# The last first-layer feed-forward matmul as a step of its own, ScalarE's transfers issued by SyncE, and a later slot for the second group-norm scale

## The diff under test

It does four things. `fc1` keeps three of its four matmuls; the fourth, which waits for the first Gelu because it writes to the bank that this Gelu reads, becomes `fc1_last` at slot 23. The second layer `fc2` moves from slot 24 to slot 26. The three transfers that ScalarE issued (`load_x`, `shift`, `bc_store`) are issued by SyncE, between its loads of B and C, at slots given by the `S_` constants; the wait of `bc_store` for the products is dropped, since SyncE's own loads before it have waited for them, and the store of the output is issued one group later. The second group-norm scale `norm_scale(u + 1, 1)` moves from slot 29 to 30, and with it ScalarE's steps that are placed relative to it.

```diff
--- before.py
+++ after.py
@@ -34,12 +34,13 @@
 LEAD_DRV, LEAD_EXP, LAG = 1, 6, 4
 DBANKS, DU_BANK, Y_BANK, W_BANK, V_BANK = 3, 3, 4, 5, 7
 
-F_Z, F_ZC, F_CONV, F_SILU, F_BC, F_BCC, F_STORE, F_DT, F_ABS, F_E, F_LN = 0, 1, 2, 7, 8, 9, 10, 10, 11, 12, 13
+F_Z, F_ZC, F_CONV, F_SILU, F_BC, F_BCC, F_DT, F_ABS, F_E, F_LN = 0, 1, 2, 7, 8, 9, 10, 11, 12, 13
 F_X1, F_X2, F_DTS = 12, 15, 18
 B_YZ, B_OUTP, B_YMC, B_YVAR, B_YRSTD, B_YN = LAG + 1, 9, 10, 11, 13, 19
-B_FC1, B_GELU, B_FC2, B_XI, B_XK = 20, 22, 24, 28, 29
-U_LOADX, U_HAT, U_MEAN, U_CEN, U_SQ, U_VAR, U_RSTD, U_XG, U_XN, U_SHIFT = 0, 3, 4, 5, 6, 7, 8, 12, 14, 15
-U_XG1, U_WOUT, U_FIN, U_RES = 29, 29, 31, 1
+B_FC1, B_GELU, B_FC1L, B_FC2, B_XI, B_XK = 20, 22, 23, 26, 28, 29
+U_HAT, U_MEAN, U_CEN, U_SQ, U_VAR, U_RSTD, U_XG, U_XN = 3, 4, 5, 6, 7, 8, 12, 14
+U_XG1, U_WOUT, U_FIN, U_RES = 30, 29, 31, 1
+S_LOADX, S_STORE, S_SHIFT = 0, 22, (28, 40)
 
 
 def exists(u):
@@ -307,24 +308,63 @@
                 sp.dma_start(outv[bass.ds(b, 1), :, :, bass.ds(t * T, T)].rearrange("b p j t -> p b j t"),
                              fin[:, :, :].rearrange("p (a j) t -> p a j t", a=1)).then_inc(u_out, 16)
 
+            def load_x(u):
+                wait(sp, u_xg, NJ * u)
+                sp.sem_inc(q_turn, 1)
+                sp.dma_start(xl[:, :].rearrange("p (a j t) -> p a j t", a=1, j=NJ),
+                              x1s[bass.ds(u, 1)].rearrange("u p j t -> p u j t")).then_inc(u_xl, 16)
+
+            def shift(u, j):
+
+                sp.wait_ge(u_xn, u * NJ + (j + 1))
+                for c in range(2):
+                    own, other = slice(c * DM, c * DM + DM), slice((1 - c) * DM, (1 - c) * DM + DM)
+                    sp.dma_start(xn[other, j, c, 1:3 + T], xn[own, j, c, 0:2 + T]).then_inc(u_shift[j], 16)
+
+            def bc_store(u, j):
+
+                s = 2 * u + j
+                sp.wait_ge(p_bcc, s + 1)
+                sp.dma_start(bcd[j].rearrange("c w n t -> (c w n) t"), bct[:, :]).then_inc(p_bcst, 16)
+
             whole = 2 * NQ // RGRP
             late = whole * 3 // 4
 
+            def beside(u, g):
+
+                slot = g * RGRP
+                if exists(u + 1):
+                    if slot == S_LOADX:
+                        load_x(u + 1)
+                    for j in range(NJ):
+                        if slot == S_SHIFT[j]:
+                            shift(u + 1, j)
+                for j in range(2):
+                    fu, fj = next_of(u, j)
+                    if slot == j * NQ + S_STORE and exists(fu):
+                        bc_store(fu, fj)
+
             def turn(b, t, v):
                 load_res(v)
-                for g in range(late):
+                for g in range(whole):
                     load_bc(v + 1, g)
-                store_out(b, t, v)
-                for g in range(late, whole):
-                    load_bc(v + 1, g)
-
+                    beside(v + 1, g)
+                    if g == late:
+                        store_out(b, t, v)
+
+            load_x(0)
+            shift(0, 0)
+            bc_store(0, 0)
+            shift(0, 1)
             for g in range(whole):
                 load_bc(0, g)
+                beside(0, g)
             with sp.Fori(0, NB - 1) as b:
                 with sp.Fori(0, UPB) as t:
                     turn(b, t, sp.snap(b * UPB + t))
-            with sp.Fori(0, UPB - 1) as t:
+            with sp.Fori(0, UPB - 2) as t:
                 turn(NB - 1, t, sp.snap(t + (NB - 1) * UPB))
+            turn(NB - 1, UPB - 2, NU - 2)
             load_res(NU - 1)
             store_out(NB - 1, UPB - 1, NU - 1)
             sp.wait_ge(u_out, 16 * (NU + 1))
@@ -469,11 +509,6 @@
             act.wait_ge(s_c, 1)
             act.preload_act_table_set(EXP_LN)
 
-            def load_x(u):
-                wait(act, u_xg, NJ * u)
-                act.dma_start(xl[:, :].rearrange("p (a j t) -> p a j t", a=1, j=NJ),
-                              x1s[bass.ds(u, 1)].rearrange("u p j t -> p u j t")).then_inc(u_xl, 16)
-
             def norm_hat(u):
                 act.wait_ge(u_xl, 16 * (u + 1))
                 for j in range(NJ):
@@ -512,13 +547,6 @@
                     ins = act.activation(xn[rows, j, c, 3:], xhat[rows, j, :], ACT.Identity, bias=c_bn[rows, j:j + 1])
                 ins.then_inc(u_xn, 1)
 
-            def shift(u, j):
-
-                act.wait_ge(u_xn, u * NJ + (j + 1))
-                for c in range(2):
-                    own, other = slice(c * DM, c * DM + DM), slice((1 - c) * DM, (1 - c) * DM + DM)
-                    act.dma_start(xn[other, j, c, 1:3 + T], xn[own, j, c, 0:2 + T]).then_inc(u_shift[j], 16)
-
             W2 = PS[:, W_BANK:W_BANK + 2, :].rearrange("p a t -> p (a t)")
 
             def z_copy(u, j):
@@ -563,13 +591,6 @@
                 act.wait_ge(p_bc, s + 1)
                 wait(act, p_bcst, 16 * s)
                 act.activation(bct[:, :], PS[0:2 * 2 * NS, W_BANK, :], ACT.Copy).then_inc(p_bcc, 1)
-
-            def bc_store(u, j):
-
-                s = 2 * u + j
-                act.wait_ge(p_bcc, s + 1)
-                wait(act, q_prod, NQ * (s - 1))
-                act.dma_start(bcd[j].rearrange("c w n t -> (c w n) t"), bct[:, :]).then_inc(p_bcst, 16)
 
             def y_copy(u, j):
                 act.wait_ge(p_op, 2 * u + j + 1)
@@ -629,7 +650,7 @@
                             decays(u + du, q)
                         if exists(fu):
                             for step, at in ((z_copy, F_ZC), (silus, F_SILU), (dt_abs, F_ABS), (dt_exp, F_E),
-                                             (dt_log, F_LN), (bc_copy, F_BCC), (bc_store, F_STORE)):
+                                             (dt_log, F_LN), (bc_copy, F_BCC)):
                                 if s == at:
                                     step(fu, fj)
                         if exists(bu):
@@ -637,15 +658,13 @@
                                 if s == at:
                                     step(bu, bj)
                         if j == 0 and exists(u + 1):
-                            for step, at in ((load_x, U_LOADX), (norm_hat, U_HAT), (norm_sq, U_SQ), (norm_rstd, U_RSTD)):
+                            for step, at in ((norm_hat, U_HAT), (norm_sq, U_SQ), (norm_rstd, U_RSTD)):
                                 if s == at:
                                     step(u + 1)
                             if s == U_XN - 1:
                                 history(u + 1, 0)
                             if s == U_XN:
                                 norm_out(u + 1, 0)
-                            if s == U_SHIFT:
-                                shift(u + 1, 0)
                         if s == B_XK and exists(fu):
                             skip_path(fu, fj)
                         if j == 0:
@@ -653,8 +672,6 @@
                                 history(u + 1, 1)
                             if s == U_XG1 + 1 and exists(u + 1):
                                 norm_out(u + 1, 1)
-                            if s == U_XG1 + 2 and exists(u + 1):
-                                shift(u + 1, 1)
                             if s == U_FIN and exists(u - 1):
                                 final(u - 1)
 
@@ -794,13 +811,15 @@
                     pe.wait_ge(u_fin, u)
                 else:
                     pe.wait_ge(p_ab, s + 3)
-                for h, c, dst in ((0, 0, W[0]), (0, 1, W[1]), (1, 0, V), (1, 1, W[0])):
-                    if h * c:
-                        pe.wait_ge(p_g1, s + 1)
+                for h, c, dst in ((0, 0, W[0]), (0, 1, W[1]), (1, 0, V)):
                     ins = pe.matmul(dst, wfc1[c * DM:(c + 1) * DM, h * P:(h + 1) * P], yn[c * DM:(c + 1) * DM, :],
                                     start=True, stop=True)
                     if c:
                         ins.then_inc(p_f1, 1)
+
+            def fc1_last(u, j):
+                pe.wait_ge(p_g1, 2 * u + j + 1)
+                pe.matmul(W[0], wfc1[DM:P, P:2 * P], yn[DM:P, :], start=True, stop=True).then_inc(p_f1, 1)
 
             def fc2(u, j):
                 pe.wait_ge(p_gel, 2 * u + j + 1)
@@ -848,7 +867,7 @@
                                 if s == F_CONV + c:
                                     conv(fu, fj, c)
                         if exists(bu):
-                            for step, at in ((out_proj, B_OUTP), (y_var, B_YVAR), (fc1, B_FC1), (fc2, B_FC2)):
+                            for step, at in ((out_proj, B_OUTP), (y_var, B_YVAR), (fc1, B_FC1), (fc1_last, B_FC1L), (fc2, B_FC2)):
                                 if s == at:
                                     step(bu, bj)
                         if j == 0:
```

## The computation

```python
x_norm = layernorm(x_flat, g_norm, b_norm)
xs = (the four 64-channel chunks of x_norm)            # (16, L, 64), L = 16384
xz = xs @ W_in.T;  xc, z = xz[..., :128], xz[..., 128:]
xc = silu(causal_conv_of_4_taps(xc) + b_conv)
x_dbl = xc @ W_xproj.T                                  # dt part, B (16), C (16)
dt = softplus(x_dbl[..., :4] @ W_dt.T + b_dt)
a, bx = exp(dt * A), dt * B * xc                        # 16 states for each of 128 channels
h_t = a_t * h_(t-1) + bx_t;  y_t = sum_n h_t[n] * C_t[n]
ym = ((y + xc * D_par) * silu(z)) @ W_outp.T
yn = layernorm(ym, g_norm1, b_norm1)
yn = gelu(yn @ W_fc1.T + b_fc1) @ W_fc2.T + b_fc2
ym = yn + skip_scale * xs
out = x + silu(batchnorm(ym.as_image @ W_out.T))
```

## Where the time went without the edit

| what | value |
|---|---|
| time, median of 3 runs | 18101.67 us (18082.38 to 18108.58) |
| the profiled execution: its own time | 18081.22 us |
| its span | 18079.6 us |
| VectorE (DVE) busy | 17290.4 us, 96% |
| TensorE (PE) busy | 14730.2 us, 81% |
| GpSimd (POOL) busy | 13384.5 us, 74% |
| ScalarE (ACT) busy | 12172.7 us, 67% |
| mean granted clock of TensorE | 0.896 of full speed |
| scan L1093, 8192 times | 1275 ns each |
| drive L1084, 8192 times | 681 ns each |

### Its profile

How to read it: one execution, slowest core, us unless ns; L and a number is a source line. 1 busy time by engine, 2 the same in 40 slices (tenths; PEclk the granted TensorE clock), 3 DMA queues, 4 the chain that set the end, 5 groups by cost and what they waited for, 6 DMA issues and landing times.

```text
span 18079.6 us, 195402 instructions
## 1 busy us (share of the span) xinstructions
PE 14730.2 (81%) x32306; PEld 5519.8 (31%) x32306; DVE 17290.4 (96%) x19618; ACT 12172.7 (67%) x16084; POOL 13384.5 (74%) x14289
## 2 busy tenths in 40 slices
PE   1777888888888888888888888888888888888888
PEld 0332333333333333333333333333333333333332
DVE  8888999999999999999999999999999999999999
ACT  0113777777777777777777777777777777777776
POOL 0002888888888888888888888888888888888887
PEclk9898888898889888888888889888888888899988
DMA  4324888888888888888888888888888888888887
GB/s 173 113 109 153 281 282 278 282 280 283 280 283 282 282 282 281 279 279 280 280 281 280 283 278 284 278 282 282 281 280 281 282 281 280 279 284 283 285 277 259
DMA packets 1353745, 4807.92 MB, mean 266 GB/s; under 512 B 157016, under 2 KB 157536, under 8 KB 1337312
## 3 DMA queue, kind: packets, MB, share of 16 engines
q1 hardware_dynamic: 1256416, 4572.24, 74.7%
q10 hardware_dynamic: 79872, 168.09, 2.9%
q0 software_dynamic: 17408, 67.11, 1.0%
HBM read 4571.69 MB, written 167.77 MB: 262 GB/s over the span
## 4 chain that ended last, share of the span: by engine, by line
DVE 26%; issue 24%; ACT 21%; PE 16%; POOL 10%; DVEq 1%; ACTq 1%; DMA 1%; POOLq 0%; SPq 0%
DVE arena L1093 14%; ACT arena L619 8%; PE PS L829 7%; POOL arena L383 7%; DVE arena L1022 4%; DVE PS L1084 3%; PE PS L817 2%; PE PS L800 2%; POOL rlu L389 2%; PE PS L826 2%; ACT wlog L559 2%; PE PS L809 1%; ACT vab L557 1%; ACT L589 1%; ACT arena L589 1%
## 5 line engine op out<-in xcount | busy, mean ns | idle before, releaser
L383 POOL TENSOR_TENSOR arena<-arena 128x512 f32<-128x512 f32 x8192 | 10509.8, 1289 | 1343.3 <-DVE arena L1093 920.3
L1093 DVE TENSOR_TENSOR_SCAN arena<-arena,init,PS 128x512 f32<-128x512 f32 x8192 | 10446.4, 1275 | 0.2
L829 PE MATMUL PS<-arena,ident 128*128 128x512 f32 x16384 | 8185.1, 633 | 581.5 <-POOL arena L383 581.4
L619 ACT ACTIVATE arena<-dt,aneg 128x512 f32<-128x512 f32 x8192 | 5489.8, 713 | 1242.0 <-DVE arena L1093 1146.2
L1084 DVE TENSOR_TENSOR PS<-arena,PS 128x512 f32<-128x512 f32 x8192 | 5580.8, 681 | 114.6 <-DVE PS L1060 105.4
L829 PEld LDWEIGHTS PS<-arena,ident 128*128 128x128 f32 x16384 | 3172.1, 202 | 5507.5 <-issue 3740.5
L800 PE MATMUL PS<-yn,wfc 64*128 64x512 f32 x2048 | 1328.8, 975 | 1543.4 <-ACT arena L589 865.9
L377 POOL TENSOR_TENSOR init<-arena,keepc 128x2 f32<-128x2 f32 x4096 | 915.3, 223 | 1132.9 <-DVE arena L1093 1128.9
L356 POOL DMA_DIRECT2D x_scratch<-arena x64 | 48.4, 756 | 1577.1 <-DVEq L1026 1542.9
L716 PE MATMUL PS<-arena,dgw 128*128 128x512 f32 x2048 | 936.9, 618 | 316.6 <-DVE dgw L1008 169.7
L826 PE MATMUL PS<-xc,dgd 128*128 128x512 f32 x1024 | 896.5, 972 | 364.8 <-DVE yz L1101 364.8
(11 more groups left out here) (152 smaller groups left out, 13246.3 us busy)
## 6 DMA issues: line engine op xcount, KB each, us to landing
arena<-bc_scratch SPq DMA_DIRECT2D x8192, 512.0 KB, 5.0
xn<-xn ACTq DMA_DIRECT2D x512, 128.5 KB, 4.0
arena<-in_x SPq DMA_DIRECT2D x64, 1024.0 KB, 4.7
x_scratch<-arena POOLq DMA_DIRECT2D x64, 1024.0 KB, 4.6
xl<-x_scratch ACTq DMA_DIRECT2D x128, 512.0 KB, 7.1
arena<-x_scratch SPq DMA_DIRECT2D x128, 512.0 KB, 5.6
out_y<-fin SPq DMA_DIRECT2D x128, 512.0 KB, 6.0
arena<-in_x SPq DMA_DIRECT2D x48, 1152.0 KB, 5.0
```

What stands on the lines that cost most here:

```text
L383: pool.tensor_tensor(prod[:, r, :], hst[:, r, :], crep[:, q % RING, :], ALU.mult).then_inc(q_prod, 1)
L619: act.activation(decay[:, q % DEEP, :], dt[:, j, c * T:(c + 1) * T], ACT.Exp, scale=aneg[:, n:n + 1]).then_inc(q_exp, 1)
L829: pe.matmul(PS[:, Y_BANK, :], ident[:, :], prod[:, q % DEEP, :], start=False, stop=(n == NS - 1), skip_group_check=True).then_inc(q_sum, 1)
L1093: dve.tensor_tensor_scan(hst[:, q % DEEP, :], decay[:, q % DEEP, :], PS[:, drive_bank(q), :], init[:, q:q + 1], ALU.mult, ALU.add).then_in ...
```

## Timing with the edit

New time over old: 0.9888, so faster.

| | before | changed kernel |
|---|---|---|
| time, median | 18104.42 us (18082.38 to 18108.58, 4 runs) | 17896.36 us (17890.46 to 17908.17, 4 runs) |
| ratio, with its 95% interval | | 0.9888 (0.9871 to 0.9905) |
| span of the profiled execution | 18079.6 us | 17906.5 us |
| VectorE busy | 17290.4 us | 17362.2 us |
| mean granted clock of TensorE | 0.896 | 0.916 |

The changed kernel is 208 us faster, 1.1%. The ratios with their intervals are taken over all the fast runs, and so can differ a little from the quotient of two medians.

What follows compares the result with a forecast made beforehand. The prediction took VectorE to bound the long stage, with TensorE's order deciding its stall at the add. Saving 1.9 us times 127 units, 240 us, with transfers and scale at nothing, gave 17860 us, range 17735 to 18080.

Steps and rivals of the forecast that it cites:

- The bound and the place of the wait: Long stage: VectorE busy 96% of the span, its one sizeable wait the add after the feed-forward block, 338.7 us in 121 times.
- How much of the stall stays: VectorE's add after the feed-forward block: about 0.9 us of stall per unit left, 1.9 us times 127 units saved, 240 us.
- The bounds of 0 to 2.5 us for each half: TensorE behind the gate: 10.3 us at the faster pace to 14.9 at the slower, against the 12.4 us VectorE allows.
- The reason given for the faster pace: TensorE's sums: with the long idle time gone, mostly 0.91 us a sum in the first half, a mixture with 1.26 in the second.
- The transfers and the later slot of the scale: Transfers moved off ScalarE and the scale moved from slot 29 to 30: priced at nothing.
- touches no wait of VectorE: Claim that moving the transfers off ScalarE and the scale to slot 30 affects no VectorE wait; priced at nothing.

## Afterwards

### Why the prediction was nearly right in its sum, and where its steps missed

**The cause.** VectorE is the bound of the long stage, and its one long pause was the add after the feed-forward block, 2.81 us in each of the 128 units of 512 pixels. TensorE, which runs its own list in order, had stood still for 6.17 us in front of the last first-layer matmul, waiting for ScalarE's Gelu. Only afterwards did it do L826 (the matmul with D, which waits for VectorE's product `yz`, called the gate here) and five sums (the matmuls that add GpSimd's products into PSUM), which were ready. Taking that one matmul out and putting it behind L826 and four sums is the whole gain. With it made a step of its own at slot 23 instead of 20 (a unit has 64 slots), and everything else as before, the kernel took 17877.98 us against 18103.24 us; the full change took 17896.36 us against 18104.42 us; the transfers alone, moved to SyncE, gave 18092.34 us against 18096.16 us.

**The bound and the place of the wait** were read rightly: the wait at the add fell from 338.7 to 43.9 us in the steady stretch (from 2500 us to 200 us before the end).

**How much of the stall stays** was mis-sized. The forecast was that 0.9 us a unit remains and 1.9 us is saved; 0.37 us remained and 2.44 us was saved. The bounds of 0 to 2.5 us for each half, from TensorE's pace behind the gate, held: in the unit looked at, 11.7 us in one half (no stall) and 13.2 us in the other (0.82 us), where VectorE allows 12.4; the longest wait at the add in the steady stretch was 0.9 us.

**The reason given for the faster pace** of the sums was that the long idle time is gone. The pace came much as forecast in this unit (four sums in 4.07 us in the first half, in 5.56 us in the second, the last three in 2.84 us in both), but the reason failed: TensorE's granted clock fell all the same. Stretches of the same halves of the changed kernel (stretch, length, busy time of PE, PEld, DVE, ACT, POOL, then PEclk, DMA share, GB/s):

```profile
9054.00:9057.00 3.00, 1.05 (x2) 0.22 (x2) 3.00 (x5) 2.92 (x7) 3.00 (x3) 1.00 0.76 221
9057.00:9061.00 4.00, 3.75 (x6) 1.17 (x6) 4.00 (x6) 3.98 (x7) 4.00 (x5) 0.53 0.67 232
9063.00:9067.00 4.00, 4.00 (x9) 1.53 (x7) 4.00 (x5) 1.81 (x2) 4.00 (x5) 0.87 0.84 262
...
9115.00:9119.00 4.00, 0.44 (x2) 0.00 (x0) 4.00 (x6) 4.00 (x8) 4.00 (x5) 0.96 0.84 285
9119.00:9123.00 4.00, 3.77 (x6) 1.17 (x6) 4.00 (x6) 3.30 (x5) 4.00 (x5) 0.50 0.66 213
9127.00:9130.00 3.00, 3.00 (x6) 1.07 (x5) 3.00 (x4) 0.00 (x0) 3.00 (x4) 0.68 0.78 235
```

It still drops to the lower level of 1.2 GHz ahead of the sums in both halves, after TensorE had waited for VectorE's norm (2.12 and 3.60 us idle). The difference that the timelines show is that the matmul with D (L826 before, L845 after) and the sums begin when the gate is ready, so that TensorE, busy from there on, is back at the upper level before the last sums. Nor does the mean clock set the time: with the matmul taken out, the second layer at slot 26 and the scale at 30, but the transfers still on ScalarE, the kernel ran at 0.905 and took 17880.69 us; the changed kernel with the scale put back ran at 0.919 and took 17880.31 us.

**The transfers and the later slot of the scale** (VectorE's second group-norm scale, moved from slot 29 to 30) were priced at nothing, and alone the transfers are worth nothing: 0.9996 (0.9986 to 1.0006). With the scale put back to slot 29 the changed kernel took 17880.31 us, 16 us less than with it at 30, inside the intervals of the ratios. But "touches no wait of VectorE" was wrong. With the stall gone, drives (VectorE's products in front of the scans) wait 62.6 us (0.52 us a unit) for a load of B in the changed kernel, and 29.6 us with the scale back at 29; in both kernels with the same matmul order and the transfers on ScalarE there is no such wait. VectorE's timeline and SyncE's list at one of these waits show how it comes about:

```profile
6165.33 0.67 DVE L1089 TENSOR_TENSOR xi<-PS,xk 128x512 f32<-128x512 f32 x1
6167.58 0.70 DVE L1103 TENSOR_TENSOR PS<-arena,PS 128x512 f32<-128x512 f32 x1 [1.59 <-DMA arena<-bc_scratch]
```

```profile
6158.44 0.32 SPq L297 DMA_DIRECT2D arena<-bc_scratch  x1
6158.87 1.12 SPq L322 DMA_DIRECT2D xn<-xn  x2
6160.09 1.85 SPq L297 DMA_DIRECT2D arena<-bc_scratch  x3
```

The two shifted copies are issued between loads of B and C. All 53 waits are of this kind: the load waited for is the first one behind the two copies and lands 5.0 to 7.7 us after its issue (median 6.8, against 4.9 for all these loads), and the drive that waits stands right behind the add (L1089). With the transfers on SyncE and the old stall at the add in place no drive waited: the stall came just ahead of that drive. Whether the removal of these 62.6 us would be worth their full length is not settled: the kernel with the same matmul order and scale slot, but with the transfers on ScalarE, was 16 us faster, inside the intervals of the ratios.

**What the prediction had no term for** is that some VectorE instructions get longer where it no longer pauses. `dt_x` (VectorE's product of `dt` and `xc`, four times a unit) cost 0.61 us a unit more in the changed kernel. With the same matmul order, but the transfers on ScalarE and the scale at slot 29, the loss sat in the scale instead (991 ns on the mean against 730 before). In all five kernels in which the last first-layer matmul is a step of its own one of the two was longer (the scale 914 to 1153 ns, or `dt_x` 903 to 942 ns); in the three that keep it in its old place neither was (724 to 730 and 768 to 790 ns). Timelines of VectorE and then GpSimd in the changed kernel show how one such instruction grows:

```profile
9331.40 0.73 DVE L1072 SCALAR_TENSOR_TENSOR xhat<-xl,cols,rstd 128x512 f32<-128x512 f32 x1
9332.05 1.77 DVE L1079 TENSOR_TENSOR PS<-dt,xc 128x512 f32<-128x512 f32 x1
```

```profile
9331.57 1.69 POOL L423 TENSOR_TENSOR arena<-arena 128x512 f32<-128x512 f32 x1 [0.36 <-DVE arena L1112]
```

GpSimd's product, 1.29 us on the mean, starts in the middle of the scale and ends 0.4 us late, at 9333.26; `dt_x`, 0.68 us at its median, ends 0.56 us after that, at 9333.82. Read from these rows, each waits out the other; both VectorE instructions read two operands from SBUF. It is so throughout: in the steady stretch of the changed kernel all 195 of the 481 `dt_x` that took over 0.74 us started while a GpSimd instruction ran and ended 0.55 to 0.56 us after its end; in 42 more that started so, it was GpSimd's instruction that was long (1.81 to 1.82 us), and `dt_x` took at most 0.70. No run took GpSimd's work away or moved it, so that GpSimd is the cause of the longer mean is read from the timelines, not tried. The Trainium skill, page "SBUF — State Buffer", section "Who interferes with whom", has this as an exclusive lock between a VectorE instruction with two SBUF inputs and a GpSimd instruction that reads SBUF; the trace agrees, with 1.77 us for an instruction of 0.68.

So the forecast of 17860 us came near 17896.36 us in part by luck: two misses partly cancelled, 0.54 us a unit too little saved at the add, and 1.13 us a unit given back elsewhere that had no term in the sum. Another part is the spread of the executions: 240 us were forecast, the medians lie 208 us apart, the two profiled executions only 173.

### What to carry to other kernels

In an engine's fixed list, a step that waits for another engine stops everything behind it; put such a step late, shortly in front of its reader, with ready work ahead of it. Here that alone gave all of the gain, and moving its successor two slots later without it cost 2.8%. When a pause of the bounding engine goes, look for what used that pause: here three kernels with 97.5, 66.1 and 0 us of waiting at the add all took about 17880 us, since the time came back as longer instructions and waits for others. Count an instruction's mean duration beside its waits, since a busy share does not tell them apart.

### What the runs showed of the hardware

In these traces VectorE's two instructions with two SBUF operands were at times longer in their own duration instead of leaving VectorE idle, and each such `dt_x` of the changed kernel started while GpSimd ran: `dt_x` took between 671 and 1776 ns there (median 680), and the scale up to 1809 ns (median 731) in the kernel with the new matmul order, the transfers on ScalarE and the scale at slot 29. The drives, which read one operand from SBUF and one from PSUM, stayed between 666 and 698 ns in the changed kernel, though about half of them (3926 of 7684) started while GpSimd ran. TensorE's granted clock fell to 0.50 to 0.53 of full speed (the lower level, 1.2 GHz) after it had been idle for 2.12 and 3.60 us in the changed kernel (busy for 1.05 of the 3 us and 0.44 of the 4 us up to then), and not only in the wait of 6.17 us of the kernel before, where it was 0.50 between 9023 and 9025 us.
